# Rows ahead of the outputs taken last one first, with their state summed in PSUM, in a gated-linear-attention layer between two int8 feed-forward blocks

**Profile.** How to read it: one execution, slowest core, us unless ns; L and a number is a source line. 1 busy time by engine, 2 the same in 40 slices (tenths; PEclk the granted TensorE clock), 3 DMA queues, 4 the chain that set the end, 5 groups by cost and what they waited for, 6 DMA issues and landing times.

```text
span 1187.5 us, 22080 instructions; the slowest of 8 cores (1180.9 to 1187.5 us)
## 1 busy us (share of the span) xinstructions
PE 1112.5 (94%) x8708; PEld 729.4 (61%) x8708; DVE 683.5 (58%) x1095; ACT 350.9 (30%) x588; POOL 153.2 (13%) x158
## 2 busy tenths in 40 slices
PE   4569798999999999999999999999999999999997
PEld 3236354657857857857857857857858744444443
DVE  6686868564374374374374374374342356666666
ACT  1513131331451451451451451441441410001100
POOL 1388876100000000000000000000000000000000
PEclk9689898999999999999999999999999999999999
DMA  8423433111001001001001001000007112332221
GB/s 279 121 75 121 142 124 124 49 43 55 18 36 55 18 37 55 18 36 55 18 37 55 18 37 55 18 36 36 2 36 226 77 36 74 123 121 108 107 89 71
DMA packets 26916, 84.57 MB, mean 71 GB/s; under 512 B 4928, under 2 KB 4928, under 8 KB 26816
## 3 DMA queue, kind: packets, MB, share of 16 engines
q1 hardware_dynamic: 22304, 67.45, 16.4%
q0 software_dynamic: 4224, 14.68, 3.8%
q10 hardware_dynamic: 288, 1.05, 0.4%
HBM read 53.81 MB, written 29.36 MB: 70 GB/s over the span
## 4 chain that ended last, share of the span: by engine, by line
PE 89%; DVE 5%; DVEq 2%; ACT 2%; issue 1%; DMA 1%; ACTq 0%
PE PS L327 19%; PE PS L366 16%; PE PS L487 14%; PE PS L382 14%; PE PS L298 6%; PE PS L503 4%; PE PS L449 2%; PE PS L469 2%; PE PS L350 2%; PE PS L313 2%; PE PS L430 1%; PE PS L457 1%; DMA XS<-x 1%; DVE BC L704 1%; PE PS L289 1%
## 5 line engine op out<-in xcount | busy, mean ns | idle before, releaser
L487 PE MATMUL PS<-WV,WQ 128*128 128x512 bf16 x768 | 170.1, 382 | 2.8 <-ACT R L972 2.8
L327 PE MATMUL PS<-WV,UTH 128*128 128x512 bf16 x704 | 162.8, 385 | 1.3 <-DVE UTL L691 1.1
L487 PEld LDWEIGHTS PS<-WV,WQ 128*128 128x128 bf16 x768 | 75.4, 98 | 94.9 <-issue 5.8
L382 PE MATMUL PS<-UTH,WG 128*128 128x256 bf16 x1024 | 129.0, 273 | 0.0
L327 PEld LDWEIGHTS PS<-WV,UTH 128*128 128x128 bf16 x704 | 68.1, 99 | 87.0 <-issue 13.1
L382 PEld LDWEIGHTS PS<-UTH,WG 128*128 128x128 bf16 x1024 | 98.8, 98 | 17.5 <-issue 4.6
L1151 POOL TENSOR_SCALAR HBD<-HS,PAR 128x256 f32<-128x256 f32 x32 | 17.9, 571 | 699.5 <-PE PS L457 555.4
L366 PE MATMUL PS<-UTH,WK 128*128 128x256 bf16 x704 | 87.5, 273 | 0.0
L327 PE MATMUL PS<-WV,UTL 128*128 128x512 bf16 x352 | 83.2, 379 | 0.0
L298 PE MATMUL PS<-WF,UQT 128*128 128x512 bf16 x320 | 74.0, 385 | 3.4 <-ACT UQT L908 3.4
L366 PEld LDWEIGHTS PS<-UTH,WK 128*128 128x128 bf16 x704 | 68.8, 98 | 11.5
(11 more groups left out here) (170 smaller groups left out, 1766.6 us busy)
## 6 DMA issues: line engine op xcount, KB each, us to landing
XS<-x SPq DMA_DIRECT2D x20, 512.0 KB, 4.0
x2s<-XS SPq DMA_DIRECT2D x16, 512.0 KB, 2.7
os<-OFS SPq DMA_DIRECT2D x16, 512.0 KB, 2.6
WQ<-os SPq DMA_DIRECT2D x16, 512.0 KB, 4.4
WK<-x2s SPq DMA_DIRECT2D x16, 512.0 KB, 3.6
y<-WK SPq DMA_DIRECT2D x16, 512.0 KB, 2.6
WG<-wf SPq DMA_DIRECT2D x8, 512.0 KB, 15.4
WQ<-wv SPq DMA_DIRECT2D x4, 512.0 KB, 20.3
```

The costliest lines, as they stand in the source:

```text
L327: ins = e.matmul(ps, x[:, dt * 256 + il * 128:dt * 256 + (il + 1) * 128], WV[:, c:c + 512], start=(n == 0), stop=(n == 23))
L382: ins = e.matmul(ps[:, m * 256:(m + 1) * 256], WG[:, c:c + 128], x[:, dt * 256:(dt + 1) * 256], start=(n == 0), stop=(n == 23))
L487: ins = e.matmul(ps, OT[t % 4][:, b:b + 128], WV[:, c:c + 512], start=(n == 0), stop=(n == 23))
```

**Starting point.**

- time, median of 3 runs (lowest, highest): 1189.71 us (1189.23, 1190.19)
- the profiled execution, its own time: 1189.52 us
- its span (slowest core; the others from 1180.9): 1187.5 us
- mean granted TensorE clock, by core: 0.976 to 0.979
- busy: PE, PE weight loads, DVE, ACT, POOL: 94%, 61%, 58%, 30%, 13% of the span
- the chain that ended last: PE, DVE, DVE queue, ACT: 89%, 5%, 2%, 2%
- granted clock at 30 to 60, 60 to 90, 115 to 140, 165 to 190 us: 0.66, 0.83, 0.86, 0.86
- granted clock at 215 to 320 us, stretch by stretch: 1.00

**Reference program.**

```python
x = x + 0.5 * ffn(layernorm(x), rhs)          # q = round(lhs / scale), 1024 x 1024 product, scaled back
x = x + attn(layernorm(x), Wq, Wk, Wv, Wgk1, Wgk2, bgk2, Wg, gnw, Wo)
x = x + 0.5 * ffn(layernorm(x), rhs)
# in attn, 16 heads, DK = 32, DV = 64:
gk = log_sigmoid(x @ Wgk1 @ Wgk2 + bgk2) / 16
h = h * exp(gt)[..., None] + kt[..., None] * vt[..., None, :]     # scan over the rows
ot = einsum('bhk,bhkv->bhv', qt * scale, h)
o = o * rsqrt(mean(o * o, axis=-1) + EPS) * gnw * g * sigmoid(g)
return o @ Wo
```

**Modification.** The host hands each core its 768 rows ahead in reversed order. The decay sum of these rounds then runs from the outputs backwards, over 256 columns at a time, with a start value (`carry`) taken over from the round before, and k is weighted with exp of the sum up to, and without, its own row. All six state products so add into one PSUM bank, which `dve_h` copies once, behind the last. In these rounds the order of PE's work is another: u's transposes stand between and behind the two k products, both tk ahead of both s, f1 of the first tile ahead of the last v, and a v product starts on the high half of its input alone. At the start, PE begins round 0 with one tile's u; ScalarE splits Wv's chunks 4 and 5 earlier and rounds three chunks of WF instead of four, VectorE five.

```diff
--- before.py
+++ after.py
...
         signal(nm, fronts)
-    for nm in ("t_tk", "t_s", "v_h", "a_khn"):
+    for nm in ("t_tk", "t_s", "a_khn"):
         signal(nm, fronts[:-1])
+    signal("v_h", [(NP - 1, 1)] + main[:-1])
     for nm in ("t_f1", "v_f1", "t_v", "a_v"):
         signal(nm, halves(fronts))
-    for nm in ("t_z", "t_gk", "a_z", "a_abs", "a_l", "a_ep", "a_em", "v_m", "v_bc", "v_var", "a_istd"):
+    for nm in ("t_z", "t_gk", "a_z", "a_abs", "a_l", "a_ep", "v_m", "v_bc", "v_var", "a_istd"):
         signal(nm, rounds)
+    signal("a_em", mains)
     for nm in ("t_q", "v_qt"):
...
     chunks8 = [(c,) for c in range(8)]
-    A_ROUND = (0, 2, 4, 6)
+    A_ROUND = (0, 3, 6)
     for nm in ("a_wvh", "g_wvl", "g_wkh", "g_wk", "v_wfm"):
...
     def state_bank(r, il):
-        return 3 if il == 0 else (4 if is_main(r) else 7)
+        return 4 if is_main(r) and il == 1 else 3
+    def khn(r, il):
+        return QT[:, 0:KD] if il == 1 and not is_main(r) else KHN[:, :]
...
                 plan_v(r, il, h)
+                if not is_main(r) and il == 1:
+                    plan_f1(r + 1, h)
         if is_main(r):
...
             plan_k(r, u)
-            if not is_main(r):
-                plan_f1(r + 1, u)
         if is_main(r):
...
                 e.wait_ge(*at("a_ms", n - 1, 0, 1))
-        elif il == 1:
-            e.wait_ge(*(at("v_h", n - 1, 1) if n > 0 else at("a_abc")))
+        elif n == 0 and il == 1:
+            e.wait_ge(*at("a_abc"))
         src = (YB, SCR)[il]
...
     def pe_v(e, r, il, h):
         if h == 0:
-            e.wait_ge(*at("v_ul", r, il))
+            e.wait_ge(*at("a_uh", r, il))
         if r == 0 and il + h == 0:
             e.wait_ge(*at("g_wvl", 7))
+            e.wait_ge(*at("a_wvh", 7))
         ps = unit(e, "v", r, il, h)
...
         for x, lo in ((UTH, 0), (UTH, 1), (UTL, 0)):
+            if x is UTL and h == 0:
+                e.wait_ge(*at("v_ul", r, il))
             for dt in range(8):
...
     def pe_gk(e, r):
         e.wait_ge(*at("a_z", r))
-        if r > 0:
+        if r > NP:
             e.wait_ge(*at("v_h", r - 1, 1))
...
     def pe_tk(e, r, il):
         e.wait_ge(*at("v_kt", r, 1))
+        if il == 1 and not is_main(r):
+            e.wait_ge(*at("a_khn", r, 0))
         if r > NP and il == 0:
...
     def pe_s(e, r, il):
         e.wait_ge(*at("a_khn", r, il))
...
         b = state_bank(r, il)
-        if not is_main(r):
-            if r > 0 and il == 0:
-                e.wait_ge(*at("v_h", r - 1, 0))
-        else:
+        first, last = is_main(r) or (r, il) == (0, 0), is_main(r) or (r, il) == (NP - 1, 1)
+        if is_main(r):
             if il == 0 and r == NP:
...
                 ins = e.matmul(bank(b)[hh * 32:(hh + 1) * 32, mc * DV:(mc + 1) * DV],
-                               KHN[:, h * 32:(h + 1) * 32], VS[:, il * D + h * DV:il * D + (h + 1) * DV],
-                               start=True, stop=True, tile_position=(0, hh * 32))
+                               khn(r, il)[:, h * 32:(h + 1) * 32], VS[:, il * D + h * DV:il * D + (h + 1) * DV],
+                               start=first and (mc == 0 or is_main(r)), stop=last and (mc == 3 or is_main(r)),
+                               tile_position=(0, hh * 32), skip_group_check=not is_main(r))
         done(ins, "t_s", r, il)
...
     def pe_a(e, r, il):
...
     def tensor_body(e):
         pe_setup(e)
-        for il in range(2):
-            pe_u(e, 0, il)
-        for r in range(NR):
+        pe_u(e, 0, 0)
+        for r in range(NP):
+            pe_v(e, r, 0, 0)
+            if r == 0:
+                pe_u(e, 0, 1)
+                pe_v(e, r, 0, 1)
+                pe_z(e, r)
+                pe_v(e, r, 1, 0)
+                pe_gk(e, r)
+                pe_uq(e, r + 1, 0)
+            else:
+                pe_z(e, r)
+                pe_v(e, r, 0, 1)
+                pe_gk(e, r)
+                pe_uq(e, r + 1, 0)
+                pe_v(e, r, 1, 0)
+            pe_uq(e, r + 1, 1)
+            pe_f1(e, r + 1, 0)
+            pe_v(e, r, 1, 1)
+            pe_f1(e, r + 1, 1)
+            pe_qk(e, "k", WK, r, 0)
+            pe_u(e, r + 1, 0)
+            pe_qk(e, "k", WK, r, 1)
+            pe_u(e, r + 1, 1)
+            for il in range(2):
+                pe_tk(e, r, il)
+            for il in range(2):
+                pe_s(e, r, il)
+        for r in range(NP, NR):
             more = r + 1 < NR
...
             pe_v(e, r, 1, 1)
-            if not is_main(r):
-                pe_uq(e, r + 1, 0)
-                pe_qk(e, "k", WK, r, 0)
-                pe_uq(e, r + 1, 1)
-                pe_f1(e, r + 1, 0)
-                pe_qk(e, "k", WK, r, 1)
-                pe_f1(e, r + 1, 1)
-                for il in range(2):
-                    pe_tk(e, r, il)
-                    pe_s(e, r, il)
-                for il in range(2):
-                    pe_u(e, r + 1, il)
-                continue
             if more:
...
     def dve_setup(e):
-        e.memset(HS[:, :], 0.0)
         e.memset(KHN[:, 0:128], 1.0)
...
         e.wait_ge(*at("t_rsb"))
-        for c, back in ((0, None), (1, None), (2, 1), (3, None), (4, 3), (5, None), (6, 5), (7, None), (None, 7)):
+        for c, back in ((0, None), (1, None), (2, 1), (3, 2), (4, None), (5, 4), (6, 5), (7, None), (None, 7)):
             if c == 2:
...
                                      ALU.add, op1=ALU.add), "v_wfr", back)
+        e.memset(AMC[:, 0:4], 0.0)
         e.wait_ge(*at("a_abc"))
...
     def row(il):
...
+    def carry(r):
+        return AMC[:, (r % 2) * 4:(r % 2 + 1) * 4]
     def dve_decay(e, r):
...
         e.drain()
-        for s in range(8):
-            b = BC[:, s * 128:(s + 1) * 128]
-            ins = e.tensor_tensor_scan(b, b, EP[:, s * 128:(s + 1) * 128], 0.0, ALU.add, ALU.subtract)
+        if is_main(r):
+            for s in range(8):
+                b = BC[:, s * 128:(s + 1) * 128]
+                ins = e.tensor_tensor_scan(b, b, EP[:, s * 128:(s + 1) * 128], 0.0, ALU.add, ALU.subtract)
+        else:
+            for mc in range(4):
+                b = BC[:, mc * 256:(mc + 1) * 256]
+                ins = e.tensor_tensor_scan(b, b, EP[:, mc * 256:(mc + 1) * 256], carry(r)[:, mc:mc + 1],
+                                           ALU.add, ALU.subtract)
         done(ins, "v_bc", r)
+        if r + 1 < NP:
+            e.drain()
+            e.tensor_copy(carry(r + 1).unsqueeze(2), BC[:, :].rearrange("p (c x) -> p c x", x=256)[:, :, 255:256])
     def dve_qt(e, r, u):
...
     def dve_kt(e, r, u):
...
         if u == 0:
-            e.wait_ge(*at("a_em", r))
+            e.wait_ge(*at("a_em" if is_main(r) else "a_ep", r))
+        w = BC if is_main(r) else EP
         done(e.tensor_tensor(KT[:, u * 512:(u + 1) * 512], bank(unit_bank["k", r, u]),
-                             BC[:, u * 512:(u + 1) * 512], ALU.mult), "v_kt", r, u)
+                             w[:, u * 512:(u + 1) * 512], ALU.mult), "v_kt", r, u)
     def dve_am(e, r, il):
...
     def dve_h(e, r, il):
...
         e.wait_ge(*at("t_s", r, il))
+        if not is_main(r):
+            done(e.tensor_copy(HS[:, :], bank(state_bank(r, il))[:, 0:256]), "v_h", r, il)
+            return
         if (r, il) > (NP - 1, 1):
...
     def vector_body(e):
         dve_setup(e)
-        for il in range(2):
-            dve_apply(e, 0, il)
-        for il in range(2):
-            dve_u(e, 0, il)
-        for il in range(2):
-            dve_ul(e, 0, il)
+        dve_apply(e, 0, 0)
+        dve_u(e, 0, 0)
+        dve_apply(e, 0, 1)
+        dve_ul(e, 0, 0)
+        dve_u(e, 0, 1)
+        dve_ul(e, 0, 1)
         e.wait_ge(d_small, 16 * 22)
...
         done(e.tensor_tensor(w1[:, :, LOW:2 * LOW], src, w1[:, :, 0:LOW], ALU.subtract), "v_w1")
-        for r in range(NR):
+        for r in range(NP):
+            dve_stats(e, r + 1)
+            dve_scales(e, r + 1)
+            dve_magic(e, r + 1, 0)
+            dve_magic(e, r + 1, 1)
+            dve_decay(e, r)
+            for il in range(2):
+                dve_apply(e, r + 1, il)
+                dve_u(e, r + 1, il)
+            for u in range(2):
+                dve_kt(e, r, u)
+            for il in range(2):
+                dve_ul(e, r + 1, il)
+        dve_h(e, NP - 1, 1)
+        for r in range(NP, NR):
             more = r + 1 < NR
...
                 dve_magic(e, r + 1, 1)
-            if not is_main(r):
-                dve_kt(e, r, 0)
-                dve_apply(e, r + 1, 0)
-                dve_kt(e, r, 1)
-                dve_u(e, r + 1, 0)
-                dve_apply(e, r + 1, 1)
-                dve_h(e, r, 0)
-                dve_u(e, r + 1, 1)
-                dve_h(e, r, 1)
-                for il in range(2):
-                    dve_ul(e, r + 1, il)
-                continue
             dve_qt(e, r, 0)
...
     def act_uh(e, n, il):
         e.wait_ge(*at("t_u", n, il))
+        if n > 0 and not is_main(n - 1):
+            e.wait_ge(*at("t_k", n - 1, 1))
```

(64 more changed lines are left out.)

**Effect.** New time over old: 0.9973, so close to no change.

The changed kernel takes 1186.03 us (median), the kernel before 1189.47 us: a ratio of 0.9973, 95% interval 0.9965 to 0.9982. Both are medians of 12 executions. It is faster by 0.3%, 3.4 us, where 16 us were forecast.

A forecast was written before the change was run, and what follows sets the result against it. PE was taken as the bound, almost without gaps from the first main round on, so only earlier time could be won: 7.5 us in set-up plus 8.5 in the rounds ahead, 16 us, 1189.7 to about 1173.5 us, range 1165 to 1182.

The forecast's parts named there:

- the price of the earlier question for T1: Rounds ahead, PE's transposes of the next T1: it is ready about when gk ends, costing 1 us or so each.
- The sum for the three rounds ahead: Three rounds before the main ones: waits and half clock of 19 to 20 us instead of 28.
- the state's wait: Rounds ahead, u's second transposes waiting for the state: 9.8 us in three rounds goes, with most half clock behind it.
- 8.5 for the rounds ahead: Three rounds before the main ones: 8.5 us won, from fewer waits and less half clock.
- the set-up, 7.5 us: Before round 0's first v product: f1 ends some 3 us earlier, v starts some 4.5 sooner, 7.5 in all.
- VectorE's scans ahead of f1's bank: Rounds ahead, v's last product waits for the bank while DVE scans: about 4.5 us in round 0, 1.2 in the others.
- The way to the other side: Rounds ahead: the bank waiting for DVE's scans costs PE some 8 us every round, gaps halve the clock: 1193 us; slower 0.03.

**Why the prediction was wrong.**

**The main cause.** The new order in the rounds ahead gives back 13.2 of the 16.1 us that the rest of the change wins. It puts the transposes of the next rows' T1, which PE takes in program order, behind two v products and the gate, 12.9 us after a round's start, with the other two v products behind them. VectorE, held up by GpSimd's weight splits, has T1 only after 18.5 us in round 1 and 16.1 in round 2. PE stood 12.5 us for T1 in the three rounds (1.5 before), 5.7 us in round 1 alone, and part of the product behind ran at half clock (5.22 and 6.13 us instead of 3.62 in rounds 1 and 2). With the order of before put back in the rounds ahead and all else of the change kept, the kernel took 1172.8 us instead of 1186.0. With the order kept and the set-up undone it took 1184.6. How the 13.2 us divide is shown only in part: over the eight cores the waits for T1 add up to 7 to 13 us, against 0.2 at most with the order of before.

**Which step failed: the price of the earlier question for T1.** The prediction said that the next T1 is ready about when the gate's product ends, "for 1 us or so each". It measured 3.4 in round 0 (two waits), 5.7 and 3.4, and the half clock behind the last two another 1.6 and 2.5. The sum for the three rounds ahead had 19 to 20 us of waits and half clock on top of 138.6 us of pure work (three times 46.2); it measured 28.9, of which 12.5 are T1, 3.5 the copies of tk, 2.4 the gate's input, 1.5 f1's bank and the rest, 9 us, mostly lower clock. The estimate left out that GpSimd works through rounds 0 and 1 and into 2, which the timelines of the kernel before could have told: VectorE needed 12.9, 16.7 and 15.1 us from the first statistics of the next rows to the end of their T1, and eight scans took 6.0 and 6.8 us in rounds 0 and 1 and 2.6 in round 2, when GpSimd was nearly done. With GpSimd nearly silent the wait of round 1 was 1.7 us and that of round 2 nil, about what was forecast. But round 0 hardly got shorter by it (58.2 us): PE still waited 1.6 us for T1 and 2.3 for its copy, the granted clock was 0.90, and nothing was run to part these.

**Right: the state's wait goes.** In the changed kernel both the 9.8 us and the half clock behind them are gone (3.63 us for the first product of rounds 1 and 2, where 5.66 and 5.05 stood). The state in PSUM alone gave 1177.1 us against 1188.7: 11.6 us. With that part alone the wait ahead of the second transposes fell from 9.8 to 3.9 us; the rest of it was for that tile's own layer norm, and the product behind it was still slow, 5.0 and 4.1 us for 15 of its 16 matmuls. Another 4.5 us came from the waits around the second T1 (4.9 us before, 0.4 then), which the prediction does not name. The first of the rounds got 4 us shorter and the second 6 (52.1 and 52.8 us instead of 56.2 and 59.2).

**A near number that supports nothing.** The kernel with the order of before and all else of the change stands at 1172.8 us, next to the 1173.5 that were forecast for the whole. That is chance: its terms are 11.6 us for the state and 4.3 for the set-up, where 8.5 for the rounds ahead and 7.5 were put down.

**Too high: the set-up, 7.5 us.** It was made of two terms. From the end of f1 to the first v product 4.5 us were to be won, and 4.2 were (10.1 us instead of 14.3). But the last f1 was to end 3 us sooner and ended 0.7 sooner (60.08 us instead of 60.80; over the eight cores 59.1 to 60.6 instead of 59.1 to 60.8, so hardly at all), since ScalarE had its last chunk rounded at 57.56 us instead of 58.76, only 1.2 sooner. Together v began 4.9 us sooner on the slowest core, 4.2 by the medians of the cores. GpSimd's second split now waits for the scales' diagonal, so that write fell from 3.04 to 1.23 us, but the splits then met VectorE's next operations in the changed kernel:

```profile
34.72 2.53 DVE L683 TENSOR_SCALAR YB<-YB,ST 128x1024 f32<-128x1024 f32 x1
...
39.85 2.45 DVE L691 TENSOR_SCALAR T<-YB 128x1024 bf16<-128x1024 f32 x1
```

which took 0.75 and 0.69 us before, so that the first T1 was ready at 42.3 us instead of 38.5. Nor is the early v kept: the first v product takes 5.14 us instead of 3.61, the second tile's transposes stand behind the first v product, VectorE begins on the next rows at 81.6 us instead of 78.5, and the gate waits 2.4 us for a copy (ZS) that ScalarE has queued behind the statistics of those rows. The set-up alone gave 2.9 us; on top of the state in PSUM, with the old order, 4.3; with the new order nothing (1186.0 us with it, 1184.6 without).

**Too high: VectorE's scans ahead of f1's bank, 4.5 us in round 0 and 1.2 in the others.** That wait was 1.3 us in round 0 and 0.2 in round 1, and PE reached it later than forecast, held by T1. That this is why it was short is likely and not shown: with GpSimd nearly silent, and T1 early, the wait did not come at all.

**The way to the other side** that was named, 8 us a round for that bank, did not come: 1.5 us in three rounds. The mechanism was near the mark (VectorE's chain behind PE's new order, and the half clock behind each gap), but the wait came at another place, for T1.

**What stays open.** The order was put back as a whole. Whether moving the third v product ahead of T1's transposes alone would do was not tried; VectorE's decay follows those transposes in its own program, so the wait might only move to f1's bank.

**What to carry to other kernels.**

An engine that takes its work in program order pays for the first instruction that isn't ready, so before moving one up, compare two times from the same origin: when the new order asks for its input, and when the producer has it, measured in the rounds where the producer is slowest. Here that was 12.9 against 18.5 us in the worst round, and the new order ate 13 us of 16. And where a change has several parts, time them apart: the state in PSUM won 11.6 us by itself.

**What was not expected of the hardware.**

GpSimd's elementwise work stretched VectorE's far beyond its own share. A `tensor_scalar` of 128x1024 from float32 to bf16 took 0.69 us alone and up to 2.46 beside it, one on 128x2 numbers 1.97 instead of 0.17, eight scans of 128x128 6.8 us instead of 2.63. Two others did not change: the four of L724, which read PSUM (1.65 us), and `bn_stats` (0.68 us). The Trainium skill, "SBUF — State Buffer", section "Who interferes with whom", says of VectorE's two-port modes that whichever engine issues first holds the shared ports for its whole instruction while the other is blocked; the 128x2 operation that ended with GpSimd's 2.12 us subtraction, a `tensor_tensor` with both inputs in SBUF, was held in the same way. The operations stretched most were small ones in a chain, where such a wait is many times their own length. Without that work the kernel before took 1177.1 us instead of 1188.7, as much as the PSUM sum won, for an engine that is busy only 13% of the span.

Four scans of 256 columns take as long as eight of 128 when nothing disturbs them (2.68 and 2.63 us), so halving their number wins nothing by itself. Beside GpSimd's splits the four took 3.8 to 5.9 us and the eight 6.0 and 6.8 in the kernel before.
